# Attention pieces reordered with ropes in three products, and the causal mask added by VectorE inside the row maximum

**Profile.** One profiled execution on the slowest core, in us unless ns is written; L12 is line 12 of the kernel. 1 busy time (PEld: TensorE's weight loads), 2 busy tenths in 40 slices (PEclk: granted clock), 3 DMA queues, 4 the chain that ended last, 5 costly groups with the idle time before them and its releaser, 6 DMA issues.

```text
span 1245.9 us, 30134 instructions
## 1 busy us (share of the span) xinstructions
PE 1151.2 (92%) x11339; PEld 884.8 (71%) x11339; DVE 1015.7 (82%) x1950; ACT 816.6 (66%) x1897; POOL 839.9 (67%) x1004
## 2 busy tenths in 40 slices
PE   4988799999999999999999999999999986668898
PEld 3876477877778787777777777778778665336556
DVE  6676788988898888988888989889888887996752
ACT  4665577777767777777777777777777644347441
POOL 4984587786969596876869696877869532761132
PEclk9989899999999999999999999999999999889899
DMA  9990568877987869698779878677787998241053
GB/s 270 282 208 26 119 149 170 155 157 169 188 171 160 164 140 170 153 198 177 148 164 156 170 142 177 140 162 153 156 171 150 185 186 247 43 73 22 1 85 85
DMA packets 603889, 188.19 MB, mean 151 GB/s; under 512 B 581312, under 2 KB 596816, under 8 KB 603488
## 3 DMA queue, kind: packets, MB, share of 16 engines
q1 hardware_dynamic: 602720, 182.85, 70.9%
q0 software_dynamic: 1024, 3.42, 1.0%
HBM read 32.72 MB, written 8.26 MB: 33 GB/s over the span
## 4 chain that ended last, share of the span: by engine, by line
POOL 38%; PE 32%; DVE 15%; issue 5%; DMA 4%; ACT 3%; SPq 2%; POOLq 0%; DVEq 0%; ACTq 0%
PE PS L1337 6%; PE PS L1339 6%; PE PS L1338 6%; POOL rs L2124 5%; POOL rot L2138 5%; POOL ph L2151 4%; DVE mx L1898 4%; POOL kr L2130 4%; POOL rs L2123 3%; POOL pl L2154 3%; POOL qr L2143 3%; PE PS L1509 3%; POOL rot L2142 3%; PE PS L1505 2%; PE PS L1506 2%
## 5 line engine op out<-in xcount | busy, mean ns | idle before, releaser
L1898 DVE TENSOR_REDUCE mx<-PS 128x1 f32<-128x512 f32 (+2 forms) x512 | 294.2, 619 | 103.8 <-PE PS L1339 103.4
L1505 PE MATMUL PS<-v_h,pT_h 128*128 128x129 f16 (+1 forms) x1856 | 224.8, 221 | 0.9 <-ACT o_s L1587 0.8
L1506 PE MATMUL PS<-v_l,pT_h 128*128 128x128 f16 (+1 forms) x1856 | 224.7, 220 | 0.0
L2151 POOL CAST ph<-pr_end 128x705 f16<-128x705 f32 (+1 forms) x128 | 113.4, 886 | 144.5 <-ACT pr_end L1683 144.5
L1918 DVE TENSOR_TENSOR pl<-pr,ph 128x1024 f16<-128x1024 f32 x128 | 192.1, 1501 | 0.0
L1337 PE MATMUL PS<-kT_h,qT_h 128*128 128x512 f16 (+2 forms) x512 | 181.6, 355 | 7.6 <-ACT pr L1683 6.3
L1505 PEld LDWEIGHTS PS<-v_h,pT_h 128*128 128x128 f16 (+1 forms) x1856 | 182.3, 98 | 4.2 <-DMA pT_h<-ph 0.9
L1506 PEld LDWEIGHTS PS<-v_l,pT_h 128*128 128x128 f16 (+1 forms) x1856 | 182.4, 98 | 2.5
L1339 PE MATMUL PS<-kT_h,qT_l 128*128 128x512 f16 (+2 forms) x512 | 180.8, 353 | 0.0
L1338 PE MATMUL PS<-kT_l,qT_h 128*128 128x512 f16 (+2 forms) x512 | 180.8, 353 | 0.0
L1683 ACT ACTIVATE pr<-PS,nb 128x1024 f32<-128x1024 f32 x128 | 143.8, 1123 | 54.7 <-DVE nb L1906 54.7
(11 more groups left out here) (291 smaller groups left out, 2907.5 us busy)
## 6 DMA issues: line engine op xcount, KB each, us to landing
stage<-in_ctxT SPq DMA_DIRECT2D x8, 800.5 KB, 8.2
weights_kept<-relay SPq DMA_DIRECT2D x30, 128.0 KB, 2.3
ctx_kept<-ctx SPq DMA_DIRECT2D x4, 800.5 KB, 10.7
ctx<-ctx_kept SPq DMA_DIRECT2D x8, 400.2 KB, 4.2
relay<-in_w_lanes SPq DMA_DIRECT2D x14, 204.9 KB, 3.6
stage<-in_wq SPq DMA_DIRECT2D x4, 512.0 KB, 4.8
relay<-in_wo SPq DMA_DIRECT2D x4, 512.0 KB, 4.2
pT_h<-ph SPq DMA_TRANSPOSE x128, 3.8
```

The source lines that it names most:

```text
L1505: mm(PS[:, OB, 0:DH + 1], pT_h[0:rows, slot, t, :], v_h[0:rows, par, v, :], start=t == 0, stop=False)
L1506: mm(PS[:, OB, 0:DH], pT_h[0:rows, slot, t, :], v_l[0:rows, par, v, :], start=False, stop=False)
L1898: dve.reduce_max(mx[:, c:c + 1], PS[:, c, 0:cols(u % LT, c)], AX_X).then_inc(mx_part, 1)
L2151: pool.tensor_copy(ph[:, slot, HALF:LAST + w], pr_end[:, 0:BANK + w]).then_inc(pool_hi, 1)
```

**Starting point.**

- profiled execution: 1247.73 us, span 1245.9 us
- granted TensorE clock, mean: 0.978
- PE busy: 1151.2 us (92%)
- VectorE (DVE) busy: 1015.7 us (82%)
- GpSimd (POOL) busy: 839.9 us (67%)
- ScalarE (ACT) busy: 816.6 us (66%)

**Computes.**

```python
q = rms_norm((x @ wq).reshape(B, L, 16, 128), q_norm_w)
k = rms_norm((x @ wk).reshape(B, L, 4, 128), k_norm_w)
v = (x @ wv).reshape(B, L, 4, 128)
k_ctx = rms_norm((h_ctx_kv @ wk_ctx).reshape(B, T, 4, 128), k_norm_w)      # T = 1601
v_ctx = (h_ctx_kv @ wv_ctx).reshape(B, T, 4, 128)
q = q * cos + rotate_half(q) * sin
k = k * cos + rotate_half(k) * sin
k_full, v_full = concatenate([k_ctx, k], 1), concatenate([v_ctx, v], 1)    # each repeated for 4 query heads
mask = concatenate([zeros((L, T)), where(j > i, -inf, 0)], 1)
probs = softmax(einsum('blhd,bmhd->bhlm', q, k_full) / sqrt(128) + mask)
return einsum('bhlm,bmhd->blhd', probs, v_full).reshape(B, L, 2048) @ wo
```

**Change tried.** The causal mask is no longer added by a fourth product of TensorE (identity times mask, 128 columns). VectorE adds it on the masked 128 columns of the last chunk in a tensor_tensor_reduce that writes the masked scores back to PSUM and gives their maximum; a second reduction takes the other columns of that chunk. The context pieces come ahead of "self" and "rem", the key transposes are spread over four units in the order 1 to 5, both query pieces are made two groups ahead (the second also in the preparation), the output projection's jobs move, and one set of scales per four rows replaces seven sets by six, with a place of its own for each. A rotation reads its two halves swapped in one product where it had two.

```diff
-PIECES = ["q0", "q1", "self", "rem"] + [("ctx", i) for i in range((CT - 1) // 2)]
+PIECES = ["q0", "q1"] + [("ctx", i) for i in range((CT - 1) // 2)] + ["self", "rem"]
...
-KQ_STEPS = 5
-
-
-JOBS_AT = [[("out", 0), ("out", 1), ("piece", 1)],
-           [("piece", 2), ("piece", 3), ("piece", 4)],
-           [("piece", 5), ("q", 0), ("piece", 6)],
-           [("piece", 7), ("piece", 8)],
-           [("piece", 9), ("kq", 5), ("kq", 4)],
-           [("kq", 1), ("kq", 2), ("kq", 3), ("q", 1)],
-           [("out", 2), ("out", 3)],
-           [("piece", 0)]]
+KQ = [1, 2, 3, 4, 5]
+
+
+JOBS_AT = [[("out", 0), ("out", 1), ("piece", 2), ("q", 0)],
+           [("piece", 3), ("piece", 4)],
+           [("piece", 5), ("kq", 1), ("piece", 6)],
+           [("piece", 7), ("kq", 2), ("out", 2)],
+           [("piece", 8), ("kq", 3), ("piece", 9), ("q", 1)],
+           [("piece", 0), ("kq", 4), ("kq", 5)],
+           [("piece", 1)],
+           [("out", 3)]]
 JOB_LIST = [j for jobs in JOBS_AT for j in jobs]
 RING = [j for j in JOB_LIST if j[0] != "q"]
-PREP_SCALES = [(0,), (1,), (2,), (3,), (4, 5), (6, 7), (8, 9)]
-PREP_JOBS = [("piece", 0)] + [j for j in JOB_LIST if j[0] != "out"]
+SCALES = [(0,), (1,), (2, 3), (4, 5), (6, 7), (8, 9)]
+assert [sum({"q0": REP, "q1": REP, "self": LT, "rem": 1}.get(PIECES[p], 2) for p in ps) for ps in SCALES[:-1]] == 5 * [REP]
+NEXT = [("piece", 0), ("piece", 1)]
+PREP_JOBS = [("piece", 0), ("piece", 1), ("piece", 2), ("piece", 3), ("piece", 4), ("q", 0), ("piece", 5), ("kq", 1),
+             ("piece", 6), ("piece", 7), ("kq", 2), ("piece", 8), ("piece", 9), ("kq", 3), ("q", 1), ("kq", 4), ("kq", 5)] + NEXT
+PREP_NORM = {("piece", 2): [(0,)], ("piece", 3): ["q00", "q01", (1,)], ("piece", 4): [(2, 3)], ("piece", 6): ["q10", (4, 5)],
+             ("piece", 7): ["q11"], ("piece", 8): [(6, 7)], ("kq", 3): [(8, 9), "k"]}
 
...
-POOL_ORDER = [0, "q00", "q01", 1, "q10", "q11", 2, "k", 3, 4, 5, 6, 7, 8, 9]
-POOL_AT = [["q00", "q01"], [(1,), "q10"], ["q11", (2, 3)], ["k", (4, 5)], [(6, 7), (8, 9)], [], [], [(0,)]]
-ROPES = [e for e in POOL_ORDER if isinstance(e, str)]
+POOL_AT = [["q10", "q11"], [(2, 3)], [(4, 5)], [(6, 7)], [(8, 9), "k"], [(0,)], ["q00", "q01"], [(1,)]]
+POOL_AHEAD = 5
+ROPES = ["q00", "q01", "q10", "q11", "k"]
...
-        ss = sm("ss", [P, 2 * REP + LT + CT], F32)
-        rs = sm("rs", [P, REP], F32)
+        ss = sm("ss", [P, len(SCALES) * REP], F32)
+        rs = sm("rs", [P, len(SCALES) * REP], F32)
...
-        mx = sm("mx", [P, CHUNKS], F32)
+        mx = sm("mx", [P, CHUNKS + 1], F32)
...
+        def scaled_rows(ps):
+
+            n = sum(piece_slots(q) for q in ps)
+            v = piece_rows(ps[0]) if len(ps) == 1 else kr[:, piece_tile(ps[0]):piece_tile(ps[0]) + n, :]
+            at = squares_at(ps[0])
+            return v, rs[:, at:at + n], n
...
+        def prep_group(n):
+            return 1 if n >= len(PREP_JOBS) - len(NEXT) else 0
...
                 return g - 1
-            return g + 2 if job == ("piece", 0) else g + 1
+            return g + 2 if job in NEXT else g + 1
...
+        def halves(t):
+            return t.rearrange("p t (h d) -> p t h d", h=2)
...
-                    if u in (3, 6) and not last:
-                        turn_queries(u // 3 - 1, g + 1)
+                    if u in (1, 6) and not last:
+                        turn_queries(u // 6, g + 1)
...
-                             (kT_h[:, par, k0:k0 + n], kT_l[:, par, k0:k0 + n]), True, c < CHUNKS - 1)
-                if c == CHUNKS - 1:
-                    last = mm(o[:, 0:P], identb[:, :], mask[:, :], start=False, stop=True)
+                             (kT_h[:, par, k0:k0 + n], kT_l[:, par, k0:k0 + n]), True, True)
...
-            pe.wait_ge(pc_copy, pieces_done(0, 1))
+            pe.wait_ge(pc_copy, pieces_done(1, 1))
...
-                dve.reduce_max(mx[:, c:c + 1], PS[:, c, 0:cols(u % LT, c)], AX_X).then_inc(mx_part, 1)
+                w = cols(u % LT, c)
+                if c < CHUNKS - 1:
+                    dve.reduce_max(mx[:, c:c + 1], PS[:, c, 0:w], AX_X).then_inc(mx_part, 1)
+                    return
+                dve.tensor_tensor_reduce(PS[:, c, 0:P], PS[:, c, 0:P], mask[:, :], 1.0, -3e38, ALU.add, ALU.max,
+                                         accum_out=mx[:, c:c + 1]).then_inc(mx_part, 1)
+                dve.reduce_max(mx[:, CHUNKS:CHUNKS + 1], PS[:, c, P:w], AX_X).then_inc(mx_part, 1)
...
-                dve.wait_ge(mx_part, n * CHUNKS + CHUNKS)
+                dve.wait_ge(mx_part, (n + 1) * (CHUNKS + 1))
...
-            def norm(p):
-
-                k = [ps[-1] for ps in PREP_SCALES].index(p)
-                ps = PREP_SCALES[k]
-                n = sum(piece_slots(q) for q in ps)
-                v = piece_rows(p) if len(ps) == 1 else kr[:, piece_tile(ps[0]):piece_tile(ps[0]) + n, :]
-                dve.wait_ge(rs_made, k + 1)
-                dve.tensor_tensor(v, v, rs[:, 0:n].unsqueeze(2).broadcast_to([P, n, DH]), ALU.mult).then_inc(pc_norm, len(ps))
+            def norm(ps):
+
+                v, r, n = scaled_rows(ps)
+                dve.wait_ge(rs_made, SCALES.index(ps) + 1)
+                dve.tensor_tensor(v, v, r.unsqueeze(2).broadcast_to([P, n, DH]), ALU.mult).then_inc(pc_norm, len(ps))
 
             def rope(r):
                 v, cs, sn = rope_operands(r)
                 dve.wait_ge(pc_norm, ROPE_AFTER[r[:2]])
                 wait(dve, rope_done, ROPES.index(r))
                 dve.tensor_tensor(rot[:, 0, :, :], v, cs, ALU.mult)
-                dve.tensor_tensor(rot[:, 1, :, 0:64], v[:, :, 64:DH], sn[:, :, 0:64], ALU.mult)
-                link(dve.tensor_tensor(rot[:, 1, :, 64:DH], v[:, :, 0:64], sn[:, :, 64:DH], ALU.mult))
+                link(dve.tensor_tensor(halves(rot[:, 1, :, :]), halves(v)[:, :, ::-1, :], halves(sn), ALU.mult))
                 dve.tensor_tensor(v, rot[:, 0, :, :], rot[:, 1, :, :], ALU.add).then_inc(rope_done, 1)
 
-            todo = [e for e in POOL_ORDER if isinstance(e, str) or e in [ps[-1] for ps in PREP_SCALES]]
             for n, (kind, i) in enumerate(PREP_JOBS):
                 if n == 1:
                     wo_lo_part(0)
                     l1_end(B - 1)
                 if n == 7:
                     wo_lo_part(1)
-                to = 1 if n == len(PREP_JOBS) - 1 else 0
+                to = prep_group(n)
                 kinds[kind](i, to, to, prep_bank(n))
 
-                while kind == "piece" and todo and (isinstance(todo[0], str) or todo[0] < i):
-                    e = todo.pop(0)
+                for e in PREP_NORM.get((kind, i), []) if to == 0 else []:
                     rope(e) if isinstance(e, str) else norm(e)
-                if kind == "piece" and i == NP - 1:
-                    for e in todo:
-                        rope(e) if isinstance(e, str) else norm(e)
...
-            def pieces(ps, g, first=False):
-                p, n = ps[0], sum(piece_slots(q) for q in ps)
-                at = squares_at(p)
+            def scales(ps, g):
+                at = SCALES.index(ps) * REP
+                r = rs[:, at:at + REP]
                 pool.wait_ge(pc_copy, pieces_done(ps[-1], g))
-                wait(pool, pc_norm, g * NP + p)
-                step(pool.tensor_tensor(rs[:, 0:n], ss[:, at:at + n], eps_rms[:, 0:n], ALU.add))
-                last = pool.tensor_tensor(rs[:, 0:n], rs[:, 0:n], mhalf[:, 0:n], ALU.pow)
-                if first:
-                    last.then_inc(rs_made, 1)
-                    return
-                step(last)
-                v = piece_rows(p) if len(ps) == 1 else kr[:, piece_tile(p):piece_tile(p) + n, :]
-                pool.tensor_tensor(v, v, rs[:, 0:n].unsqueeze(2).broadcast_to([P, n, DH]), ALU.mult)\
-                    .then_inc(pc_norm, len(ps))
+                step(pool.tensor_tensor(r, ss[:, at:at + REP], eps_rms[:, 0:REP], ALU.add))
+                return pool.tensor_tensor(r, r, mhalf[:, 0:REP], ALU.pow)
+
+            def pieces(ps, g):
+                v, r, n = scaled_rows(ps)
+                step(scales(ps, g))
+                pool.tensor_tensor(v, v, r.unsqueeze(2).broadcast_to([P, n, DH]), ALU.mult).then_inc(pc_norm, len(ps))
 
             def rope(p, g):
                 r = ROPES.index(p)
                 pool.wait_ge(pc_norm, g * NP + ROPE_AFTER[p[:2]])
                 wait(pool, rope_done, g * len(ROPES) + r)
                 v, cs, sn = rope_operands(p)
-                step(pool.tensor_tensor(rot[:, 0, :, :], v, cs, ALU.mult))
-                pool.tensor_tensor(rot[:, 1, :, 0:64], v[:, :, 64:DH], sn[:, :, 0:64], ALU.mult)\
-                    .then_inc(pool_step, 1)
+                pool.tensor_tensor(rot[:, 0, :, :], v, cs, ALU.mult).then_inc(pool_step, 1)
                 steps[0] += 1
-                step(pool.tensor_tensor(rot[:, 1, :, 64:DH], v[:, :, 0:64], sn[:, :, 64:DH], ALU.mult))
+                step(pool.tensor_tensor(halves(rot[:, 1, :, :]), halves(v)[:, :, ::-1, :], halves(sn), ALU.mult))
```

(23 more changed lines are left out.)

**Effect.** Slower: a run takes 1.6% more time than it did.

The changed kernel took 1270.51 us (1265.8 to 1273.23, 4 runs) beside 1250.12 us for the kernel before (4 runs): ratio 1.0162, 95% interval 1.0122 to 1.0202. It is slower by 1.6%. The profiled execution spans 1269.3 us, before 1245.9.

What follows compares the result with a forecast made beforehand. The prediction took TensorE to bound the steady groups: 1248.8 - 7.3 (mask off TensorE) + 1.2 (last group) = 1242.7, with a little idle time regained 1242 us, range 1234 to 1250.

Steps and rivals of the forecast that it cites:

- Taking preparation and order together as nought, give or take 4 us: Preparation and steady groups: new job order moves almost no TensorE work, closer keys offset evener VectorE load; net zero, ±4 us.
- The prediction's way to the slower side: Steady groups: key transposes wait for GpSimd, longer maximum delays exponentials; 0.8 us per group, 1256 us; slower chance 0.12.
- TensorE is the limit, GpSimd has 12.6 us to spare: Steady groups: TensorE busy 56.49 of 56.9 us, so only shortening or stopping its list moves the end.
- The mask's own sum: All 128 units: dropping TensorE's mask product saves 0.057 us each, 7.3 us in total, nearly all where TensorE sets the pace.
- The 1.2 us that the last group was to lose: Last group: VectorE's added mask work, 0.15 us in each of 8 units, is exposed and ends it 1.2 us later.
- The 2 us per group that ropes and scales were to free on GpSimd: Each group: three-product ropes and six sets of scales free about 2 us or more of GpSimd, claimed not the limit.

**Why the prediction was wrong.**

The forecast was 1242 us, faster by about half a per cent; the changed kernel took 1270.5, slower by 1.6%. Three parts of the change add up, each taken from a timed kernel:

| kernel | us | step |
|---|---|---|
| before | 1249 to 1250 | |
| mask on VectorE and GpSimd's ropes in three products, old order, old addresses | 1240.6 | -9 |
| all of the change, with 192 bytes of padding that keep the old addresses from the query tiles on | 1254.5 | +14 |
| the change as made | 1270.5 | +16 |

The sizes hold for this order of the steps: the same shift of addresses cost 8 us in the kernel before and 16 in the changed one.

- **The main cause was in no term of the sum: SBUF addresses.** The change removes one small tile and enlarges others, which moved the tiles of the DMA transposes from a multiple of 256 bytes to 64 bytes past one. The transposes of the probabilities then landed in 4.2 and 4.5 us in place of 3.6 and 3.8, and the DMA share of the steady groups rose from 0.80 to 0.90 with the same traffic. 192 bytes of padding alone brought the changed kernel from 1270.5 to 1254.5 us; 64 bytes of padding alone made the kernel before slower by 0.64%, to 1258.1 us.
- **Taking preparation and order together as nought, give or take 4 us, was the second failed step.** With addresses held, the new order costs some 14 us. (With it come the new sets of scales and the three-product ropes in the preparation, which no run parts from it.) In the traces of those two kernels the first steady group starts 6.6 us later, the 13 steady groups take 7.7 us longer and group 14 takes 4.4 us longer; the last stretch gives 2.0 back. Of the 7.7 us, TensorE idles 4.7 (9.5 in place of 4.7) and is busy 3.0 longer. It waits 8.6 us in 13 groups for the rotated keys, which the order puts last in GpSimd's chain and one unit ahead of their transposes, and never for them with the old order. The prediction's way to the slower side named this wait, at 0.8 us per group together with a delay of the exponentials, but gave it no part of the sum. That the wait is the cause isn't shown: the one kernel with more distance to the keys had the shifted addresses; there the wait vanished and a group took 57.55 us in place of 57.47.
- **Why the preparation is longer stays open.** It ended at 133.9 us before and at 141.3 after. With the key steps behind the pieces it ended at 138.4, but at 138.7 in a kernel with the changed preparation untouched, so this says nothing for the key steps. The later rotation of the keys and the second query piece weren't tried.
- **"TensorE is the limit, GpSimd has 12.6 us to spare" was the third failed step.** The two were coupled. With the mask alone moved, TensorE had 5.3 us less work in 13 groups and waited 6.3 us more for keys that GpSimd norms; the kernel took 1253.1 us, 0.3% more than before. Once GpSimd's ropes had three products, that wait was gone and the time was 1240.6 us. The chain that ended last had said so: GpSimd held 38% of it before, TensorE 32%, and with mask and ropes 2% and 67%. A share of busy time is no slack when an engine's list is a chain with waits inside.
- **The mask's own sum was near, the use made of it was not.** The 0.06 us less for TensorE per unit was summed as 128 x 0.057 = 7.3 us (7.7 with the 0.06 that the trace gave), and its work in 13 of 16 groups fell by 5.3. VectorE's busy time there grew by at most 13.4 us (640.27 to 653.65), and no wait on it stands out. The 1.2 us that the last group was to lose can't be told apart: the last group and all behind it took 0.6 us longer. What failed was to bank the gain without the ropes. With the rest of the change in place, the mask on TensorE or on VectorE made no clear difference: 1271.1 and 1270.5 us.
- **The 2 us per group that ropes and scales were to free on GpSimd stood on no row.** The ropes freed 4.0 with the old order (572.27 to 520.87 us of busy time in 13 groups). With the whole change GpSimd was busy for 560.14 us, 566.55 with the old addresses, against 569.95 before: 0.3 to 0.8 us less per group.
- **Group 14's 6.2 us needed the shifted addresses.** The new order issues two weight loads of 512 KB 2.2 us apart there (5.7 before), and one transpose beside them took 11.94 us to land. With the loads one by one, groups 14 and 15 took 110.6 us in place of 115.0. But with the old addresses and the loads still 2.3 us apart, group 14 took 60.3 us in place of 66.1, close to the 59.9 of before.

**What to carry to other kernels.**

When a change adds, drops or resizes any on-chip tile, compare the addresses of every tile that a DMA transposes before and after, and pad to keep them; time the change with the addresses held. Read which engine holds the chain that ended last, not who has the highest busy share: shorten the two coupled lists together, or the gain of one returns as its wait for the other. And before an event is put down to an edit, look where it falls in traces that the edit doesn't touch: the end of this preparation moved by up to 5 us among kernels with the same one.

**What the runs showed of the hardware.**

The unexpected one is the transposes' sensitivity to SBUF addresses. Over groups 1 to 13 the queue's line (packets, MB, share of 16 engines) before the change reads

```profile
q1 hardware_dynamic: 429230, 118.50, 79.7%
```

and with the same instructions and 64 bytes of padding

```profile
q1 hardware_dynamic: 428618, 118.35, 89.0%
```

A packet took 0.797 x 16 x 737.7 us / 429230 = 21.9 ns on average with the tiles on multiples of 256 bytes, and 0.890 x 16 x 743.5 us / 428618 = 24.7 ns with them 64 bytes past one: 13% more.

The packets' records show how. Nearly all are of 256 bytes, and most of these take 18 ns in both kernels. What grew is a tail: over 30 ns took 1.4% before and 9.4% with the padding. It goes by the addresses and not by the order: 1.4% also with the mask alone moved and 1.5% in the changed kernel with the old addresses, but 9.7% in the changed kernel as made.

Only these two positions were compared, so where the limit lies isn't shown. The tiles of the query transposes began on no multiple of 256 in either kernel (qn_h 96 bytes past one, then 160), and one of their two landings rose as well, from 2.5 to 3.1 us. Whether the source or the destination does it wasn't tried.

The Trainium skill, page "DMA: Bandwidth & Descriptors", section "How a descriptor splits into AXI transactions", says that a transaction has to start on a multiple of 256 bytes, so a descriptor that starts elsewhere is cut at the next boundary and pays for the bytes ahead of it. By that rule, as an estimate, 256 bytes that start 64 past a boundary cost 10 beats where aligned ones cost 8. The trace agrees in direction, with 13% on average; it doesn't show a step for every packet, as 80% of the 256-byte ones still took 18 ns.

Beside it: a tensor_tensor_reduce with an accumulator of 128 x 128 took 0.288 us and its accumulator read 0.140 us, which overlapped the next instruction.
